# One of three expert sums kept in the output tensor, and the output stored by accumulating transfers

### Which function is being tuned?

```python
# x: (B=16, S=128, L=256); E=32 experts, K=4 of them for each token, CAP=128 rows per expert, all fp32
x = x + tanh(g_xattn) * long_conv_attention(ctx, ctx, layernorm(x))
# routed experts, and one shared expert for all tokens
for each expert e:                       # buf[e]: the normed rows sent to e
    y[e] = (silu(buf[e] @ w_gate[e]) * (buf[e] @ w_up[e])) @ w_down[e]
out = zeros.at[tok].add(y[e, slot] * routing_weight)      # each token gets rows of its 4 experts
sh  = sigmoid(xn @ w_shared_gate) * ((silu(xn @ sw_gate) * (xn @ sw_up)) @ sw_down)
x = x + tanh(g_ffn) * (xn0 + out + sh)   # xn0: layernorm of x; xn: its rms norm times w_norm
```

### What was edited?

The second of the three sums is now the output tensor itself: it is zeroed at the start like the others, and its experts' rows are added to it. It is never read back. When the other two sums and the shared part are in `x_sb`, GpSimd's queue adds `x_sb` to the output by accumulating transfers, in place of ScalarE's plain stores. The third sum closes at expert 18 instead of 21, one pair of it is loaded per expert from expert 19 on and added from expert 22 on, and the weights of experts 22 to 31 are refilled after each of experts 0 to 9 instead of after every second one of 0 to 18. The sums lose their 128 spare rows: rows out of bounds are dropped.

```diff
-ACCR = B * S + CAP
-CLOSE = 21
-FIRST_ADD = 24
+CLOSE = 18
+FIRST_ADD = CLOSE + 4
...
-    accs = [nc.dram_tensor(f"expert_sum{i}", [ACCR, L], F32).ap() for i in range(3)]
+    out_rows = out.rearrange("b s l -> (b s) l")
+    expert_sum = [nc.dram_tensor(f"expert_sum{i}", [B * S, L], F32).ap() for i in range(2)]
+    accs = [expert_sum[0], out_rows, expert_sum[1]]
...
+        LAST_LOADED, IN_OUT = sum_of(E - 2), sum_of(E - 1)
...
             for e in range(E - NX):
                 sp.wait_ge(s["e_yout"], e + 1)
                 load_xe(e + NX)
-                if e % 2 == 0 and e // 2 + NW < E:
-                    refill(e // 2 + NW, e // 2)
-                if e == FIRST_ADD - 2:
+                if e + NW < E:
+                    refill(e + NW, e)
+                if e == CLOSE + 1:
                     sp.wait_ge(add_sem[2], all_added(2))
-                if e >= FIRST_ADD - 2:
-                    load_pair(2, 2 * (e - FIRST_ADD + 2))
-                    load_pair(2, 2 * (e - FIRST_ADD + 2) + 1)
-            for i in range(4, 2 * G):
-                sp.wait_ge(s["e_yout"], FIRST_ADD + i - 3)
-                load_pair(2, i)
-            for a in (1, 0):
-                sp.wait_ge(add_sem[a], all_added(a))
-                for i in range(2 * G):
-                    load_pair(a, i)
+                if e > CLOSE:
+                    load_pair(2, e - CLOSE - 1)
+            for e in range(E - NX, CLOSE + 1 + 2 * G):
+                sp.wait_ge(s["e_yout"], e + 1)
+                load_pair(2, e - CLOSE - 1)
+            sp.wait_ge(add_sem[LAST_LOADED], all_added(LAST_LOADED))
+            for i in range(2 * G):
+                load_pair(LAST_LOADED, i)
...
-                                        ye(e), None, compute_op=ALU.add, bounds_check=last_row
+                                        ye(e), None, compute_op=ALU.add, bounds_check=last_row, oob_is_err=False
                                         ).then_inc(add_sem[a], 16)
+
+            pool.wait_ge(add_sem[IN_OUT], all_added(IN_OUT))
+            for i in range(2 * G - 1):
+                pool.wait_ge(s["fin_add"], i + 1)
+                pool.dma_start(out[2 * i:2 * i + 2].rearrange("b s l -> s b l"), x_sb[:, 2 * i:2 * i + 2, :],
+                               accum_op=ALU.add).then_inc(s["out_done"], 16)
+            for b in (B - 2, B - 1):
+                pool.wait_ge(s["down_used"], GB * (G - 1) + b - (B - GB) + 1)
+                pool.dma_start(out[b], x_sb[:, b, :], accum_op=ALU.add).then_inc(s["out_done"], 16)
...
-            for i in range(2 * G - 1):
-                act_e.wait_ge(s["fin_add"], i + 1)
-                act_e.dma_start(out[2 * i:2 * i + 2].rearrange("b s l -> s b l"), x_sb[:, 2 * i:2 * i + 2, :]).then_inc(s["out_done"], 16)
-            for b in (B - 2, B - 1):
-                act_e.wait_ge(s["down_used"], GB * (G - 1) + b - (B - GB) + 1)
-                act_e.dma_start(out[b], x_sb[:, b, :]).then_inc(s["out_done"], 16)
...
-            before = {2: None, 1: 2, 0: 1}
+            before = {2: None, LAST_LOADED: 2}
...
-                if e >= FIRST_ADD:
+                if FIRST_ADD <= e < FIRST_ADD + 2 * G:
                     add_next(2, e - FIRST_ADD)
...
-            add_next(1, 0)
-            add_next(1, 1)
-            use(UNITS_END[3])
-            for i in range(2, 2 * G):
-                add_next(1, i)
             for i in range(2 * (G - 1)):
-                after(pair_mark[1, i])
-                add_sum(0, i).then_inc(s["fin_add"], 1)
+                after(pair_mark[2, i])
+                add_sum(LAST_LOADED, i).then_inc(s["fin_add"], 1)
+                if i == 0:
+                    use(UNITS_END[3])
             for i in range(2 * (G - 1), 2 * G):
-                add_next(0, i)
+                add_next(LAST_LOADED, i)
```

More of the change, by code:

```diff
@@ L308, in _ @@
                 sp.dma_start(a.rearrange("(n p) l -> p n l", p=P),
-                             zrow[:, 0:L].rearrange("p (o r) -> p o r", o=1).broadcast_to([P, ACCR // P, L])).then_inc(s["acc_init"], 16)
+                             zrow[:, 0:L].rearrange("p (o r) -> p o r", o=1).broadcast_to([P, B, L])).then_inc(s["acc_init"], 16)
             for e in range(NPRE):
@@ L369, in _ @@
             last_slot = pool.to_reg(E * CAP - 1)
-            last_row = pool.to_reg(ACCR - 1)
+            last_row = pool.to_reg(B * S - 1)
             link(pool.memset(zrow[:], 0.0))
@@ L1043, in _ @@
                 use(k)
-            add_next(1, 0)
-            add_next(1, 1)
-            use(UNITS_END[3])
-            for i in range(2, 2 * G):
-                add_next(1, i)
             for i in range(2 * (G - 1)):
-                after(pair_mark[1, i])
-                add_sum(0, i).then_inc(s["fin_add"], 1)
+                after(pair_mark[2, i])
+                add_sum(LAST_LOADED, i).then_inc(s["fin_add"], 1)
+                if i == 0:
+                    use(UNITS_END[3])
             for i in range(2 * (G - 1), 2 * G):
-                add_next(0, i)
+                add_next(LAST_LOADED, i)
             for b in range(GB):
                 if b % 2 == 0:
-                    after(pair_mark[0, 2 * (G - 1) + b // 2])
+                    after(pair_mark[LAST_LOADED, 2 * (G - 1) + b // 2])
                 last_down(b)
```

### What does the profiler show before the change?

The page is one execution under the profiler, slowest core; times in us unless marked ns, Lnnn a source line. Parts: engine busy times, 40 slices in busy tenths (PEclk is TensorE's granted clock), DMA queues, the critical chain, the costliest instruction groups (busy, mean ns, idle before and its releaser), DMA issues.

```text
span 307.6 us, 5024 instructions
## 1 busy us (share of the span) xinstructions
PE 269.6 (88%) x1492; PEld 227.4 (74%) x1492; DVE 205.7 (67%) x588; ACT 123.7 (40%) x344; POOL 192.2 (62%) x265
## 2 busy tenths in 40 slices
PE   3977839979999879899569999799999999999991
PEld 2966739968898768698458778677777777777881
DVE  4599999897989978779943721234444544676395
ACT  2447626764868000559024920243333333321200
POOL 3897993938989784884577477207666666656200
PEclk9999996999999979999998999999999999999997
DMA  5997997999941120111099982419999998974899
GB/s 158 308 331 217 321 259 241 339 348 336 307 151 55 41 78 36 50 59 43 20 244 290 259 221 76 113 48 218 215 235 207 228 215 173 250 162 54 185 352 315
DMA packets 53402, 59.65 MB, mean 194 GB/s; under 512 B 6824, under 2 KB 49000, under 8 KB 53376
## 3 DMA queue, kind: packets, MB, share of 16 engines
q1 hardware_dynamic: 42368, 47.24, 52.0%
q0 software_dynamic: 7680, 8.95, 15.3%
q10 hardware_dynamic: 3328, 3.15, 3.1%
HBM read 36.83 MB, written 27.21 MB: 208 GB/s over the span
## 4 chain that ended last, share of the span: by engine, by line
PE 42%; DVE 25%; DMA 12%; issue 9%; ACT 7%; POOL 3%; DVEq 0%; SPq 0%; POOLq 0%; ACTq 0%
PE Y L1268 10%; DMA expert_sum<-shared,ide 7%; PE pg L1109 6%; DVE arena L815 6%; PE pu L1109 4%; PE pd L1286 3%; DVE x_sb L1016 3%; PE Y L1286 3%; DVE arena L800 2%; PE Y L1259 2%; DVE arena L805 2%; DVE arena L807 2%; PE pm L1278 2%; DMA x_sb<-in_x_dram 2%; PE pg L1142 2%
## 5 line engine op out<-in xcount | busy, mean ns | idle before, releaser
L406 POOL DMA_INDIRECT dispatched<-rows,dsu x64 | 63.5, 992 | 27.8 <-issue 18.7
L482 POOL DMA_INDIRECT expert_sum<-shared,ide x32 | 49.8, 1556 | 42.2 <-DVE shared L1006 32.4
L1097 PE MATMUL Y<-arena 128*128 128x144 f32 x128 | 28.5, 306 | 12.8 <-DVE arena L807 12.8
L815 DVE TENSOR_REDUCE arena<-arena 128x128 f32<-128x1024 f32 x32 | 38.7, 1211 | 0.2
L563 ACT ACTIVATE silu<-pg 128x512 f32<-128x512 f32 x20 | 11.9, 597 | 55.7 <-PE pg L1109 55.6
L993 DVE TENSOR_TENSOR arena<-arena,Y 128x176 f32<-128x176 f32 x32 | 10.8, 338 | 35.1 <-ACT arena L713 35.1
L1097 PEld LDWEIGHTS Y<-arena 128*128 128x128 f32 x128 | 21.1, 199 | 16.7 <-issue 14.9
L706 ACT ACTIVATE arena<-Y,wn 128x128 f32<-128x128 f32 x64 | 20.0, 363 | 29.6 <-PE Y L1259 29.5
L825 DVE TENSOR_TENSOR act<-silu,pu 128x512 f32<-128x512 f32 x20 | 13.7, 686 | 25.0 <-PE pu L1109 22.1
L1098 PE MATMUL Y<-arena 128*128 128x144 f32 x128 | 27.3, 296 | 0.0
L1099 PE MATMUL Y<-arena 128*128 128x144 f32 x128 | 27.3, 296 | 0.0
(11 more groups left out here) (188 smaller groups left out, 664.4 us busy)
## 6 DMA issues: line engine op xcount, KB each, us to landing
expert_sum<-zrow SPq DMA_DIRECT2D x3, 2176.0 KB, 15.8
arena<-expert_sum SPq DMA_DIRECT2D x24, 256.0 KB, 4.9
dispatched<-zrow SPq DMA_DIRECT2D x1, 4624.0 KB, 20.3
rows<-dispatched SPq DMA_DIRECT2D x32, 144.5 KB, 3.5
arena<-in_L_ffn_w_gate_dram SPq DMA_DIRECT2D x18, 176.0 KB
arena<-in_L_ffn_w_up_dram SPq DMA_DIRECT2D x18, 176.0 KB
arena<-in_L_ffn_w_down_dram SPq DMA_DIRECT2D x18, 176.0 KB
first_slots<-in_L_ffn_w_gate_dram SPq DMA_DIRECT2D x14, 176.0 KB
```

Of the source, the lines that this page charges most:

```text
L406: pool.indirect_dma_start(buf, bass.IndirectOffsetOnAxis(ap=dsu[:, t % 2, j:j + 1], axis=0), rows[:, t % 2, j // K, :], None, bounds_check ...
L482: pool.indirect_dma_start(accs[a], bass.IndirectOffsetOnAxis(ap=ide[:, e % NO:e % NO + 1], axis=0), ye(e), None, compute_op=ALU.add, bound ...
L815: dve.tensor_reduce(oT[:, g % 2, :, 2 * HD * p:2 * HD * (p + 1)].rearrange("l e (a j) -> l a e j", a=2), Z[:, p % 2].rearrange("l (a e) j ...
L1097: pe.matmul(yv[:, 0], TT[:, h, P:L], kvv[:, 0], start=True, stop=True)
```

### How long did it take before?

| | |
|---|---|
| median of 3 runs | 306.59 us (306.44 to 307.61) |
| profiled execution | 309.32 us, span in the profile 307.6 us |
| PE busy | 269.6 us (88%) |
| DVE busy | 205.7 us (67%) |
| POOL busy | 192.2 us (62%) |
| ACT busy | 123.7 us (40%) |
| DMA queue q1 (SyncE), q0 (GpSimd), q10 (ScalarE) | 47.24, 8.95, 3.15 MB |

### Faster or slower?

New time over old: 1.0183, so slower.

The changed kernel takes 312.95 us (median of 4, 312.57 to 314.11) against 306.51 for the kernel before: ratio 1.0183, 95% interval 1.0127 to 1.0239. In the profiled executions the span went from 307.6 to 312.4 us, 4.8 us more.

What follows compares the result with a forecast made beforehand. The path was taken to run through expert-row adds and reload; shared products ending near 300 to 300.7 us, 0.5 and 3.8 could give 304.5; stores take part back, likeliest 306.5. Predicted 305.6 us, range 302.5 to 311.

Steps and rivals of the forecast that it cites:

- The prediction's sum: End of the span: shared products' end near 300 to 300.7 us, last block 0.5, accumulating transfer 3.8: could be 304.5.
- the likeliest end: End of the span with the stores' cost: 305 to 311 us, likeliest near 306.5, against 307.6 before.
- Fewer final adds: VectorE's tail: eight of sixteen final pair adds removed, 8 x 0.7 = 5.6 us on the path, and one 2 MB reload.
- that bound: Shared products at the tail: end near 300 to 300.7 us, against 301.2 before.
- the activation piece: Last activation piece: comes at about 290.8 to 291.5 us instead of 292.0, since its silu ends at 290.73.
- The first pair read back: Reload after expert 30: one sum remains to be read back; the first pair took 3.81 us before.
- VectorE's first add: After the first pair is read back: VectorE still starts near 289.5 to 290.5 us.
- The price of accumulating: Output stores: 17.5 us at the adding price as upper bound, 12 estimated; first leaves about 290.6, bytes flow from 292.
- The slower case named beforehand: Final stores: no overlap of adding transfers, or over 2 us per GpSimd descriptor list, gives 311 us; slower overall 0.33.
- Pace of the experts: Expert loop: TensorE should keep its pace per expert although weight refills and the first reload move earlier.

### Why was the prediction wrong?

The prediction was 305.6 us, with a range of 302.5 to 311; the kernel takes 312.95.

**The main cause.** At the end of its program GpSimd's sequencer runs a drain that takes 7.25 us even when nothing is in flight: with a mere wait for the stores added at the end of GpSimd's program, and no transfer moved, the kernel before took 2.4% longer, and the drain was the 7.25 us at its end. In the unaltered kernel before, GpSimd's last instruction ended at 286.3 us, and its drain was over at 293.6, 14 us before the end. The change makes GpSimd issue the last stores, so that its last instruction ends at 302.95 us and the drain at 312.1, 4.1 us after SyncE had seen every store land (308.0). Moving just the last 128 KB of output, as a plain store, to GpSimd's queue in the kernel before made it 1.4% slower, with a span of 312.4 us as well. And with the changed kernel's stores made plain, the program ended 28.7 us after VectorE had started to scale the last expert's rows when GpSimd issued them, and 22.4 us after it when ScalarE did.

**The step that failed.** The prediction's sum took the landing of the last store as the end of the span, as it was when ScalarE stored. It had no term for what GpSimd does after its last transfer; that term is the 4.1 us from 308.0, when all stores had reported, to the end of the drain at 312.1. Up to the landing the sum was nearer, but 1.5 us short: the likeliest end was 306.5 us.

**Fewer final adds.** The eight pair adds taken away were put at 5.6 us on the path. VectorE's pair adds did shrink from fourteen in 9.88 us to seven in 4.30 after the last activation piece, but its last piece ended only 2.9 us earlier (301.73 against 304.63), because it then waited for the shared products, which end at 301.21 in both traces. The prediction did see that bound, at 300 to 300.7 us; they came 0.5 us or more later than that because the activation piece still started at 292.00, not 290.8 to 291.5. The first pair read back, issued at 286.84, took 4.34 us instead of 3.81, so VectorE's first add started at 291.28 and not at 289.5 to 290.5. The saving itself is real: the changed kernel with plain stores from ScalarE's queue ran at 0.982 (0.972 to 0.992) of the kernel before, though its result leaves out the rows that were summed in the output.

**The price of accumulating.** The stores of the 2.10 MB output were put at 12 us, flowing from 292 us on. They took 12.8 us, but from 294.5 to 307.3: the first one left at 292.59 us and not at 290.6, as it waited for VectorE's first add, and until 294.5 the reload alone moved on the DMA engines. So the size was about right, and the start was put 2.5 us too early. Alone on the engines the accumulating stores moved 195 GB/s in 302 to 306 us, against about 380 for the plain stores of the kernel before, in packets of the same size, about 1 KB.

With the accumulation taken out and the stores still issued by GpSimd, a store of 256 KB landed 4.1 us after its issue (median) instead of 6.7 to 7.6, so the adding is slow and not GpSimd's queue. All stores had then reported 22.7 us after VectorE had started to scale the last expert's rows, instead of 27.1: 4.4 us, which is all that the fewer final adds save (26.6 us in the kernel before, 22.2 with plain stores from ScalarE). In the span 2.8 of them show (31.5 against 28.7): GpSimd's last instruction ended 0.9 us later after that start (22.0 against 21.1), and the drain ended 1.9 us later behind that instruction (9.2 against 7.3). The Trainium skill, page "Collectives: The Full Stack", section "The bandwidth ceiling: the fold count and why AG ≠ RS ≠ AR", reports that among four ranks a ReduceScatter, which adds, ran at about half the rate of an AllGather, which copies, and gives as the reason that the add needs two source reads. The ratio of 195 to about 380 GB/s in these traces is about the same; that the reads are the cause here, no run shows.

**The slower case named beforehand.** The prediction gave 311 us for adding transfers that do not overlap at all, or descriptor lists that take GpSimd more than 2 us each. Neither slowed the stores in that way: they took 12.8 us and not the 17.5 of no overlap, and GpSimd finished its seven lists of 256 rows in 8.57 us, one every 1.2 us. (The trace row of one such list lasts 1.2 to 3.1 us, but the rows overlap.) The lists ran ahead of the transfers: by 302.1 us lists for 1.97 MB had been written, while 1.20 MB had moved by 302. The span reached 312.4 us by the drain, which was not named.

**Pace of the experts.** TensorE was expected to keep it with the weight refills packed into the first ten experts, and did: the scaling of the last expert's rows started at 280.93 us against 280.75.

**Sum.** In the spans counted from the start of the scaling of the last expert's rows: 4.5 us gained by the change with plain stores on ScalarE's queue (26.9 to 22.4), 6.3 lost by moving them to GpSimd's queue (28.7), 2.8 lost by accumulating (31.5). The spans differ by 4.8 us and the median times by 6.4; the interval of the ratio, 1.3% to 2.4%, holds 4.8 (1.6%). What stays open: with accumulating stores in flight the drain ended 9.2 us after GpSimd's last instruction, and not 7.3 as with plain stores and in the kernel before. The last of them landed 4.3 us after that instruction, and a drain whose later part waits for landing would fit, but this was not tried by itself.

### What carries over to other kernels?

Read not only when the last transfer lands but which engine issued the last one, and look at the drain of each engine on the line where the program ends: here GpSimd's takes 7.25 us and is free only if GpSimd is done that much before the rest. Let GpSimd's last instruction, wait or transfer, come early, and give final stores to a hardware queue. An accumulating store that replaces a reload and an add in an engine ran at about half the rate of a plain one here; on the last stretch that can take back all that it saves, as the 4.4 us here did.

### What did the runs show of the hardware?

- GpSimd's drain at the end of the program: 7.25 us with nothing in flight. It ended 7.2 to 7.3 us after its last instruction where only plain stores or single adds of 128 rows were outstanding, and 9.2 us after it with accumulating stores, the last of which landed 4.3 us after the instruction. SyncE's took 7 ns, ScalarE's 0.15 to 0.6 us, VectorE's 0.5 to 0.8 us. TensorE's row was 4.08 us long in all six traces, but ended with its last matmul, to 0.1 us (297.2 + 4.1 us against 301.21 in the kernel before): it cost nothing.
- The row of a GpSimd store does not contain its transfer: the last accumulating store's row ends at 302.95 us, its data at 307.3. The Trainium skill says so as well (page "Perfetto Trace Analysis", section "DMA Instruction — SWDGE (GPSIMD)": the profiled end is that of the descriptors' generation), and this trace agrees.
- Accumulating stores from SBUF to DRAM alone on the DMA engines: 195 GB/s in 302 to 306 us; plain ones of the kernel before: 350 to 400.
